# Attention probabilities placed from two DMA queues, SyncE's and ScalarE's, in a six-layer local-attention kernel

**Trace summary.** One profiled execution on the slowest core, in us unless ns is written; L12 is line 12 of the kernel. 1 busy time (PEld: TensorE's weight loads), 2 busy tenths in 40 slices (PEclk: granted clock), 3 DMA queues, 4 the chain that ended last, 5 costly groups with the idle time before them and its releaser, 6 DMA issues.

```text
span 1614.2 us, 57270 instructions
## 1 busy us (share of the span) xinstructions
PE 1526.5 (95%) x24512; PEld 1058.9 (66%) x24512; DVE 1328.3 (82%) x2181; ACT 1042.0 (65%) x1843; POOL 1151.1 (71%) x1158
## 2 busy tenths in 40 slices
PE   5789999999999999999999999999999999999986
PEld 4356666667767666666766666666766676676665
DVE  7788888888988888888888777788888888888852
ACT  3566666677666667656766666666766776676652
POOL 4788668777877877776777666677777778778750
PEclk9899999999999999999999999999999999999998
DMA  7021112112212111311121111211131112112111
GB/s 206 1 45 33 27 27 51 27 27 58 60 40 48 43 27 40 73 44 40 26 51 40 40 40 39 61 30 27 39 71 45 40 31 47 27 26 51 27 27 51
DMA packets 50869, 70.69 MB, mean 44 GB/s; under 512 B 9397, under 2 KB 24505, under 8 KB 50617
## 3 DMA queue, kind: packets, MB, share of 16 engines
q1 hardware_dynamic: 48072, 64.41, 17.0%
q10 hardware_dynamic: 2544, 2.62, 0.5%
HBM read 18.77 MB, written 1.05 MB: 12 GB/s over the span
## 4 chain that ended last, share of the span: by engine, by line
PE 90%; issue 4%; POOL 2%; DVE 2%; ACT 1%; DMA 1%; SPq 0%; POOLq 0%; DVEq 0%; ACTq 0%
PE KB L433 32%; PE TQ L447 10%; PE TQ L491 10%; PE M L504 10%; PE SP L464 9%; PE M L538 8%; PE M L552 5%; PE SP L457 3%; POOL T L1032 1%; PE M L523 1%; PE M L514 1%; PE M L412 1%; DMA gates<-in_g_ffn 1%; POOL T L1043 1%; PE M L515 0%
## 5 line engine op out<-in xcount | busy, mean ns | idle before, releaser
L433 PE MATMUL KB<-Wqkv,YT 128*128 128x512 f32 x1152 | 607.9, 624 | 12.3 <-DVE T L859 11.1
L1032 POOL TENSOR_TENSOR T<-T 128x512 f32<-128x512 f32 x384 | 482.9, 1274 | 0.0
L1043 POOL TENSOR_TENSOR T<-T,RN 128x512 f32<-128x512 f32 x384 | 388.4, 1043 | 33.6 <-ACT RN L642 33.6
L717 ACT ACTIVATE SQ<-KB 128x512 f32<-128x512 f32 x384 | 229.5, 598 | 198.9 <-PE KB L433 197.0
L856 DVE TENSOR_TENSOR T<-KB,TA 128x512 f32<-128x512 f32 x384 | 261.8, 682 | 62.0 <-ACT SQ L717 55.6
L1018 POOL TENSOR_TENSOR PB<-PB,RS 128x1024 f32<-128x1024 f32 x96 | 182.6, 1902 | 179.7 <-DVE RS L913 177.7
L870 DVE TENSOR_REDUCE SSQ<-SQ 128x8 f32<-128x512 f32 x384 | 256.1, 678 | 30.5 <-ACT SQ L717 30.5
L859 DVE TENSOR_TENSOR T<-KB,TB 128x512 f32<-128x512 f32 x384 | 261.4, 681 | 0.0
L433 PEld LDWEIGHTS KB<-Wqkv,YT 128*128 128x128 f32 x1152 | 189.9, 192 | 105.4 <-issue 52.8
L447 PEld LDWEIGHTS TQ<-ident,T 128*128 128x128 f32 x1536 | 178.3, 141 | 85.7 <-issue 66.2
L491 PEld LDWEIGHTS TQ<-PW,V 64*64 64x64 f32 x6144 | 141.9, 137 | 134.7 <-issue 126.2
(11 more groups left out here) (74 smaller groups left out, 1789.2 us busy)
## 6 DMA issues: line engine op xcount, KB each, us to landing
PW<-PT SPq DMA_DIRECT2D x336, 128.0 KB, 2.4
Wqkv<-in_L_ffn_Wqkv SPq DMA_DIRECT2D x15, 512.0 KB, 3.8
Wo<-in_L_ffn_Wo SPq DMA_DIRECT2D x6, 512.0 KB, 4.3
PW<-PT SPq DMA_DIRECT2D x48, 64.0 KB, 2.0
W<-in_L_ffn_W SPq DMA_DIRECT2D x6, 341.0 KB
Wqkv<-in_L_ffn_Wqkv ACTq DMA_DIRECT2D x3, 512.0 KB, 9.4
T<-in_ctx ACTq DMA_DIRECT2D x4, 256.0 KB, 6.3
X<-in_x SPq DMA_DIRECT2D x4, 256.0 KB, 5.8
```

The source lines that it names most:

```text
L433: mm(KB[i % 2][:, :], YT[:, t * P:(t + 1) * P], Wqkv[:, layer(n) % 2, c * CH:(c + 1) * CH], start=True, stop=True).then_inc(chunk_mm, 1)
L717: f(SQ[:, i % SQS, :], KB[k % 2][:, :], ACT.Square).then_inc(sq_done, 1)
L1032: tt(v, v, T2[:, (8 * n + i) % T2S, :], ALU.add).then_inc(added, 1)
L1043: tt(v, v, wide(r.rearrange("p (h a) -> p h a", a=1), 2, DH), ALU.mult).then_inc(qk_ready, 1)
```

**Timings so far.**

| | before |
|---|---|
| time, median of 3 runs (lowest to highest) | 1604.53 us (1603.43 to 1613.49) |
| profiled execution: its time, its span | 1616.38 us, 1614.2 us |
| mean granted TensorE clock | 0.980 |
| busy share of the span: PE, DVE, ACT, POOL | 95%, 82%, 65%, 71% |
| chain that ended last: PE, issue, POOL, DVE, ACT, DMA | 90%, 4%, 2%, 2%, 1%, 1% |
| DMAs `PW<-PT` on SyncE's queue | 336 of 128.0 KB, 48 of 64.0 KB |
| their median time from issue to landing | 2.4 us, 2.0 us |

**Task.**

```python
def local_attention(q, k, v):            # 16 heads, n = 256, d = 64, w = 32, nw = 8
    ...
    bk2, bv2 = (look(bk), look(bv))      # the window before and the window itself: 64 keys
    ...
    sim = jnp.einsum('bhwie,bhwje->bhwij', bq, bk2) * QK_SCALE
    sim = jnp.where(mask, -jnp.finfo(sim.dtype).max, sim)
    attn = jax.nn.softmax(sim, -1)
    out = jnp.einsum('bhwij,bhwje->bhwie', attn, bv2)
    return out.reshape(b, h, n, d)

for i in range(DEPTH):                   # 6
    x = attn_layer(shift_tokens(x), Wqkv[i], q_scale[i], k_scale[i], Wo[i]) + x
    x = ffn_layer(shift_tokens(x), ln_g[i], ln_b[i], W1[i], b1[i], W2[i], b2[i]) + x
```

**Patch.** SyncE now waits only for the transpose of the first tile and issues the seven DMAs that read that tile. The seven DMAs that read the second tile, and the one of the border, are issued by ScalarE, one step later in its list: four behind `evac_turned(n - 1, 1)`, four behind `evac_turned(n - 1, 3)`. Each of the 14 moves half of what one of the seven moved, since one moved both tiles. The semaphore `pw_in` becomes two, one for each tile: the transpose of a tile waits for its own, and `attend` waits for both.

```diff
@@ -183,7 +183,7 @@
         p_rsum = sem("p_rsum")
         p_ready = sem("p_ready")
         p_turned = sem("p_turned")
-        pw_in = sem("pw_in")
+        pw_in = [sem("pw_in0"), sem("pw_in1")]
         pj_mm = sem("pj_mm")
         yc_ready = sem("yc_ready")
         fx_mm = sem("fx_mm")
@@ -282,22 +282,19 @@
                     sp.wait_ge(wo_in, 16)
                     sp.wait_ge(ffn_in, 16 * 5)
 
-            def place(half, w, v, column):
-                sp.dma_start(PW[WIN * v:WIN * v + WIN, :, column, :, :],
-                             PT[WIN * w:WIN * w + WIN, :, half, :, :]).then_inc(pw_in, 16)
-
-            def places(m):
-                sp.wait_ge(p_turned, 2 * m + 2)
+            def place_first(m):
+                sp.wait_ge(p_turned, 2 * m + 1)
                 sp.wait_ge(zeroed, 5)
                 after(sp, ot_mm, 2 * m)
                 for w in range(NWT):
-                    place(1, w, w, w % 2)
+                    sp.dma_start(PW[WIN * w:WIN * w + WIN, 0, w % 2, :, :],
+                                 PT[WIN * w:WIN * w + WIN, 0, 1, :, :]).then_inc(pw_in[0], 16)
                 for w in range(1, NWT):
-                    place(0, w, w - 1, 1 if w % 2 else 2)
-                sp.dma_start(PW[WIN * (NWT - 1):P, 0, 2, :, :], PT[0:WIN, 1, 0, :, :]).then_inc(pw_in, 16)
+                    sp.dma_start(PW[WIN * (w - 1):WIN * w, 0, 1 if w % 2 else 2, :, :],
+                                 PT[WIN * w:WIN * w + WIN, 0, 0, :, :]).then_inc(pw_in[0], 16)
 
             for m in range(NBL):
-                places(m)
+                place_first(m)
                 l = m // NB + 1
                 if 2 <= l < DEPTH:
                     if 1 <= m % NB <= 3:
@@ -471,7 +468,8 @@
                 if phase:
                     pe.wait_ge(at_mm, 2 * m + r + 1)
                 elif r == 0:
-                    pe.wait_ge(pw_in, 16 * 8 * (m + 1))
+                    pe.wait_ge(pw_in[0], 16 * 7 * (m + 1))
+                    pe.wait_ge(pw_in[1], 16 * 8 * (m + 1))
                     pe.wait_ge(v_evac, 4 * m + 4)
                     either(pe, (m + 1, tq_evac, 8 * (m + 1) + 6), (m - 1, ot_evac, 2 * m))
                 else:
@@ -597,10 +595,12 @@
                 evac_turned(n - 1, 0)
                 square(n, 1)
                 evac_turned(n - 1, 1)
+                place_own(n - 2)
                 high_half(n - 3)
                 square(n, 2)
                 evac_turned(n - 1, 2)
                 evac_turned(n - 1, 3)
+                place_next(n - 2)
                 square(n, 3)
                 evac_turned(n - 1, 4)
                 evac_turned(n - 1, 5)
@@ -630,6 +630,24 @@
                 act.wait_ge(xt_mm, n + 1)
                 f(YT[0:D // 2, :], M1[0:D // 2, 0:SEQ], ACT.Copy)
                 f(YT[D // 2:D, 1:SEQ], M1[D // 2:D, 0:SEQ - 1], ACT.Copy).then_inc(yt_ready, 1)
+
+            def place_own(m):
+                if not live(m):
+                    return
+                act.wait_ge(p_turned, 2 * m + 2)
+                act.wait_ge(zeroed, 5)
+                after(act, ot_mm, 2 * m)
+                for w in range(NWT):
+                    act.dma_start(PW[WIN * w:WIN * w + WIN, 1, w % 2, :, :],
+                                  PT[WIN * w:WIN * w + WIN, 1, 1, :, :]).then_inc(pw_in[1], 16)
+
+            def place_next(m):
+                if not live(m):
+                    return
+                for w in range(1, NWT):
+                    act.dma_start(PW[WIN * (w - 1):WIN * w, 1, 1 if w % 2 else 2, :, :],
+                                  PT[WIN * w:WIN * w + WIN, 1, 0, :, :]).then_inc(pw_in[1], 16)
+                act.dma_start(PW[WIN * (NWT - 1):P, 0, 2, :, :], PT[0:WIN, 1, 0, :, :]).then_inc(pw_in[1], 16)
 
             def roots(m):
                 if not live(m):
@@ -837,7 +855,7 @@
                 if not live(m):
                     return
                 dve.wait_ge(p_ready, 2 * m + t + 1)
-                after(dve, pw_in, 16 * 8 * m)
+                after(dve, pw_in[t], 16 * (7 + t) * m)
                 dve.transpose(PT[:, t, :, :, :], PB[:, t, :, :].rearrange("p i (h j) -> p h i j", h=2)
                               ).then_inc(p_turned, 1)
```

**Estimate beforehand.** TensorE, busy 95% of the span, was taken to bound the kernel; eight ScalarE issues less about 0.9 us slack gave 1604.5 + 48 x 3.7 = 1782 us, taken as 1778 for a little overlap, range 1705 to 1825.

**Effect.** The kernel now needs 4.2% more time.

| | before | after |
|---|---|---|
| time, median (lowest to highest) | 1609.01 us (1603.43 to 1614.83) | 1678.99 us (1678.19 to 1679.54) |
| ratio, 95% interval | | 1.0419 (1.037 to 1.0468) |
| span of the profiled execution | 1614.2 us | 1677.3 us |
| mean granted TensorE clock | 0.98 | 0.99 |

The kernel is 4.2% slower, 70 us and not 173. The span grew by 63.1 us, as the profiled execution of the kernel before took 1616.38 us, more than the median. These are rows of the page of the kernel after: the chain that ended last, by engine and by line, and the DMA issues.

A forecast was written before the change was run, and what follows sets the result against it.

The forecast's parts named there:

- 173: Whole kernel: slowdown implied by the forecast of 1778 us; slower by over 1% had chance 0.87.
- nothing could be gained from an earlier arrival of the probabilities: Loads of attend: they waited once for a PW DMA, 3.6 us in all, so the gain is 0 to 4 us.
- an issue costs 0.6 us of ScalarE's own time: ScalarE's list: each issue takes 0.6 us, smaller ones no less; eight add 4.5 to 5.1 us a step.
- the first group alone delays the copies behind it by 2.4 us: ScalarE's first four issues: they delay the pair at 811.93 by 2.4 us, part of the same sum.
- the sum: ScalarE to TensorE: eight issues less the slack reach TensorE as 3.6 to 4.2 us a step; 1604.5 + 48 x 3.7 = 1782 us.
- one slack of 0.9 us at its end: Before attend: the copy pair ended at 814.86 and attend began at 815.89, a slack of about 0.9 us.
- a lower granted clock under a less busy TensorE: TensorE: possible extra slowdown, given as the reason the range reaches up, to 1825 us; no separate size.
- the 38 that were expected: Follow-up forecast, second group alone on ScalarE: about 0.8 us a step beyond the slack before attend, +38 us.
- The rival of the prediction: ScalarE's queue: issues run beside activations, early probabilities save the few waits; 1600 us. No own chance; within 1% had 0.10.

**Why the prediction was wrong in size.**

The main cause of the 70 us is the four issues that ScalarE makes behind its second copy of transposed queries. They keep it from its next activations for 1.99 us a step; TensorE had 0.4 to 0.6 us to spare where it next needs a copy, at turn 4 (the fifth of its eight groups of transposes in a step, which overwrites what ScalarE's third copy empties), and stands there 1.37 us in each of 47 steps, 64.2 us in all; the span grew by 63.1. With those four alone on ScalarE the kernel took 1671.16 us against 1608.17; with three of the four 1639.65; with two 1610.8; with all fifteen DMAs on SyncE's queue 1610.03; and with no issue on ScalarE but useless copies of about the same length in place of the four 1678.29. That 64.2 and 63.1 lie so close is in part chance: up to the matmuls of the mask TensorE comes 1.61 us a step later, some 76 us in all, and gets 0.41 us a step back behind them.

Point by point:

- That nothing could be gained from an earlier arrival of the probabilities held. Before, the loads of `attend` waited 3.6 us in all for these DMAs. The kernel with all fifteen DMAs on SyncE took 1.0023 of the time of the one before. That they could also come too late was left out: in five steps the last DMA on ScalarE's queue took 3.3 to 3.8 us to land and `attend` waited for it, 6.3 us in all.
- That an issue costs 0.6 us of ScalarE's own time, though it moves half the bytes, held: four took 2.44 us. Three issues in place of two raised ScalarE's idle time by 0.65 us a step, and the kernel by 29 us.
- That the first group alone delays the copies behind it by 2.4 us missed a little. The first of the four ran beside the copy ahead of it (in one step the issues began at 1314.63 and the copy ran from 1314.60 to 1315.19), and 1.99 us of idle time were left. Nor did the sum have a slack ahead of turn 4, where TensorE absorbed another 0.4 to 0.6 us.
- The step that failed is the sum, in which all eight issues stood one behind another on a single path with one slack of 0.9 us at its end (1.03 us by the rows, less the 0.14 from a copy's end to the matmul that it releases): 3.7 us a step, 178 us. Between the two groups the path goes back to TensorE. With the third and fourth copies (2 and 3, counted from 0) done TensorE has turns 4 and 5, the mask and the similarities to do, 3.0 us, and only then needs copies 4 and 5, for `attend`. The second group and those copies run beside that. So the step came out 1.30 us longer and not 3.7. In one step of the timeline the copies ended at 1321.41 and the similarities at about 1321.48: both roads arrive together, and the second group's share is small: 1671.16 us without it and 1678.99 with it, runs that don't overlap (at most 1672.92, at least 1678.19), though the intervals of the two ratios, 1.0394 and 1.0419, do. Of these 8 us the waits for late DMAs at `attend`, 6.3 us, which the kernel without the second group doesn't have, are the only part with a row of its own.
- The second group was also shorter than 2.4 us for ScalarE itself. In that step it began at 1317.28, ahead of activations that stand before it in the list, since ScalarE then had work queued from the first hold-up; 0.98 us a step was left as idle time. With the second group alone on ScalarE it was 2.02 us. The Trainium skill, "Perfetto Trace Analysis", sections "DVE / Act Engine Instruction (TENSOR_ADD, Activation, etc)" and "DMA Instruction — HWDGE (DVE, Sync)", has activations pass through a wait queue and an execution FIFO ahead of the engine, while a DMA occupies the sequencer itself until its descriptors are made. The trace agrees: issues overlap the activations ahead and hold those behind, 0.61 us each.
- A last part came back, and the prediction had its sign wrong: it feared a lower granted clock under a less busy TensorE, and the lower level of the clock (1.2 and not 2.4 GHz) covered 63 us of the span before and 34 after (mean 0.98 and 0.99). Before, the clock fell at the end of pauses of TensorE of 1.7 to 2.8 us that end with no releaser in the profile; behind one of them two matmuls took 2.07 us that had taken 1.12. Between the start of `attend` and the feed-forward output it was low for 23.0 us, and for 3.4 in the changed kernel, and 0.34 of the 0.41 us a step that came back there lie in the steps in which it fell. These pauses sum to 35.6 us before (22.5 at the similarities, 13.1 at `attend`) and 29.2 after. With the second group alone on ScalarE they sum to 18.5: TensorE then waited 34.6 us at `attend` for copies and DMAs, near the 38 that were expected, and the kernel was only 17 us slower. What makes the pauses, and why they shrink, was not tested.
- The rival of the prediction, that issues run beside activations and hold nothing up, was true for the activations ahead and false for those behind.

**What to carry to other kernels.**

A DMA issue on ScalarE was an entry of 0.6 us in its list here, at 64 KB as at 256 KB. Price such an issue by the engine's next product that another engine waits for, and once for each such meeting point: delays ahead of different meeting points aren't added when the waiting engine has work of its own between them, since it is the later road that counts. Up to the slack such issues cost next to nothing (two here, +3 us), and each one past it costs its full length in every step; an idle queue, as SyncE's here, takes all of them at no cost that could be measured. And before a difference of some 10 us is explained, compare the granted clock: 1596.86 and 1615.17 us were runs of one kernel at 0.987 and 0.979.

**What the runs showed of the hardware.**

ScalarE's part that issues DMAs runs ahead of its activations: issues started up to 0.96 us before an activation that precedes them in the program (1317.28 against the copy `KT` at 1318.24), while no activation started before an issue that precedes it had ended. So the same four issues left ScalarE idle 0.98 us when activations had piled up ahead of them and 2.02 us when not. The DMAs from the two queues landed in the same median 2.0 us from issue (3.3 to 3.8 us in five steps of ScalarE's), and the halved DMA took as long to issue as the whole one, 0.59 us on SyncE's queue and 0.61 on ScalarE's. The Trainium skill, "DMA: Bandwidth & Descriptors", section "Issuing engines are not separate DMA queues", says that spreading issues over engines saves only the time to initiate them. That agrees with the kernel that put all fifteen on one queue, 1.0023 of the time before; no run here needed the time that it would save.
